# Seven products instead of eight: a Strassen form of the second feed-forward product on eight cores

### What does this kernel compute?

```python
x = x + _layernorm(attn(_layernorm(x), Wq, bq, Wk, bk, Wv, bv, Wo, bo))   # causal softmax attention
# feed-forward, _quantize(W) = clip(round(W / (mean|W| + 1e-5)), -1, 1)
h = relu(einsum('bsd,fd->bsf', _layernorm(x), _quantize(W1)) + b1)
x = x + _layernorm(einsum('bsf,df->bsd', h, _quantize(W2)) + b2)
```

### What was edited?

The second product of tiles 4 to 31 is done over pairs of tiles. With A the two tiles' `h` split in halves of d_ff (A11, A12 of the first tile, A21, A22 of the second) and B the ternary W2 split into quarters, seven products of 16 matmuls each (`ffp`, p = 0 to 6) take the place of eight:

- T1 = B12 - B11, T2 = B22 - T1, T3 = B22 - B12, T4 = B21 - T2, once, by VectorE, exact in fp8.
- S1 = A21 + A22, S2 = S1 - A11, S3 = A11 - A21, S4 = A12 - S2, for every pair, by VectorE, in bf16.
- The products are A11 B11, A12 B21, S2 T2, S1 T1, S3 T3 (T3 stands where B12 was), S4 B22, A22 T4 in that order. Sums over products are formed in PSUM: job p from 2 on takes the bank of job p - 2 once that is evicted, and p = 2, 4, 5, 6 go on adding to it. VectorE makes seven evictions a pair, where there were four.

To make room, ternary W1 is no longer held in SBUF: it is written to DRAM once and streamed for every window through three buffers of 4 slabs. The Wo jobs of the next window (8 jobs) now all come ahead of the first `ffp` of a window, each held back until the norm chain of the tile two before it is done. Wo of tiles 0 to 3 moves to earlier places among the last q and k projections, W2 is made ternary sooner, and window 0 keeps `ff2` as it was.

```diff
-            out.append(("ff2", 4 * w + i // 2, i % 2))
+            if w == 0:
+                out.append(("ff2", i // 2, i % 2))
+            elif i % 4 == 3:
+                out += [("ffp", 2 * w + i // 4, p) for p in range(7)]
...
-            if g == NG - 1 and j in (1, 4, 7, 10):
-                stream += [("wo", j // 3, 0), ("wo", j // 3, 1)]
+            if g == NG - 1 and j in (0, 2, 5, 8):
+                t = (0, 2, 5, 8).index(j)
+                stream += [("wo", t, 0), ("wo", t, 1)]
...
-            return job[1] < state["otr"] and state["batch"] > state["otr_at"][job[1]] + 1
+            return (job[1] < state["otr"] and job[1] < state["ln3"] + 2
+                    and state["batch"] > state["otr_at"][job[1]] + 1)
         if job[0] == "ff1" and job[2] == 0 and (state["ln3"] < 4 * job[1] + 4
                                                 or state["batch"] < state["ln3_at"] + 2):
             return False
-        if job[0] == "ff1" and job[1] == 0:
-            return slabs["quant"] > job[2] + 1
+        if job[0] == "ff1" and job[1:] == (0, 0):
+            return state["w1_at"] is not None and state["batch"] > state["w1_at"] + 2
...
+        if job[0] == "ffp" and job[2] == 1:
+            steps.append(("s4", job[1]))
+        elif job[0] == "ff1" and job[1] > 0 and job[2] == FC - 1:
+            steps.append(("s123", 2 * job[1]))
+        elif job[0] == "ffp" and job[2] == 3 and job[1] % 2 == 0:
+            steps.append(("s123", job[1] + 1))
+        if job[0] == "ff1" and job[2] % 4 == 3:
+            w1load()
...
+        elif job[0] == "ffp" and job[2] >= 5:
+            t = 2 * job[1] + job[2] - 5
+            first, next_ = ("ln4s", t), ("ln4x", t)
...
-                elif slabs["quant"] < 64 and ("gam",) in fjobs and g >= DENSE:
-                    if slabs["quant"] >= 32 and state["keys"]:
+                elif slabs["quant"] < 64 and ("gam",) in fjobs:
+                    if slabs["quant"] >= 32 and g < DENSE or slabs["quant"] >= 56 and ("v", NG - 1, 3, 1) not in fjobs:
                         break
                     slab(steps, "quant")
+                    if slabs["quant"] == 32:
+                        state["w1_at"] = state["batch"]
...
+            if state["w1_at"] is not None and state["batch"] > state["w1_at"] and state["w1load"] < NR:
+                w1load()
+            if slabs["quant"] == 64 and not state["proj"] and state["tsum"] < FH:
+                steps.append(("tsum", state["tsum"]))
+                state["tsum"] += 1
+            elif state["tsum"] == FH and ("ffp", 2, 0) not in fjobs and ("ff1", 1, 0) in fjobs and state["t3"] < FH:
+                for k in range(4):
+                    steps.append(("t3", state["t3"]))
+                    state["t3"] += 1
...
-        s_w1q = sb(st, "s_w1q", [128, FC * 1024], F8)
...
+        s_w1r = [sb(st, f"s_w1r{i}", [128, 4096], F8) for i in range(NR)]
...
+            if job[0] == "ffp" and job[2] >= 2:
+                b = bank_no[i - 2]
+            elif i < tail:
+                b = i % 2
+            else:
+                b = order6[nxt % 6]
+                nxt += 1
+            bank_no.append(b)
+            bank_before.append(user.get(b))
+            user[b] = i
...
+                elif s[0] == "quant" and s[1] < 32 and s[1] % 4 == 3:
+                    j = s[1] // 4
+                    e.wait_ge(v_quant, s[1] + 1)
+                    e.dma_start(d_w1q[j], s_w1r[j % NR][:]).then_inc(m_w1s[j % NR], 16)
+                elif s[0] == "w1load":
+                    n = 8 + s[1]
+                    w1_free(e, n)
+                    e.dma_start(s_w1r[n % NR][:], d_w1q[s[1] % 8]).then_inc(m_w1l[n % NR], 16)
...
+                        elif job[0] == "ffp":
+                            _, u, p = job
+                            if p < 2 and u % 2 == 0:
+                                for fc in (FH * (p + 1) - 2, FH * (p + 1) - 1):
+                                    ev_wait(e, fev[f_no[("ff1", u // 2, fc)]], a_f, v_f)
+                            elif p == 2:
+                                e.wait_ge(v_s2, u - 1)
+                                e.wait_ge(v_t2, FH)
+                            elif p == 3:
+                                e.wait_ge(v_t1, FH)
+                            elif p == 4:
+                                e.wait_ge(v_s3, u - 1)
+                                e.wait_ge(v_t3, FH)
+                            elif p == 5:
+                                e.wait_ge(v_s4, u - 1)
+                            elif p == 6:
+                                e.wait_ge(v_t4, FH)
...
+                            def h(half, t):
+                                return s_hT[:, (half * FH + k) * 512 + (t % 4) * 128:(half * FH + k) * 512 + (t % 4 + 1) * 128]
+                            def w2(half, dh):
+                                return s_w2q[:, (half * FH + k) * 1024 + dh * 512:(half * FH + k) * 1024 + (dh + 1) * 512]
+                            ks, kw = slice(k * 128, (k + 1) * 128), slice(k * 512, (k + 1) * 512)
+                            a = (h(0, 2 * u), h(1, 2 * u), s_s2[:, ks], s_s1[:, ks], h(0, 2 * u + 1), h(1, 2 * u),
+                                 h(1, 2 * u + 1))[p]
+                            b = (w2(0, 0), w2(1, 0), s_t2[:, kw], s_t1[:, kw], w2(0, 1), w2(1, 1), s_t4[:, kw])[p]
+                            m = e.matmul(bank, a, b, start=(k == 0 and p in (0, 1, 3)),
+                                         stop=(k == FH - 1), skip_group_check=True)
...
+                elif s[0] == "tsum":
+                    k = s[1]
+                    ks = slice(k * 512, (k + 1) * 512)
+                    b11, b12 = s_w2q[:, k * 1024:k * 1024 + 512], s_w2q[:, k * 1024 + 512:k * 1024 + 1024]
+                    k2 = FH + k
+                    b21, b22 = s_w2q[:, k2 * 1024:k2 * 1024 + 512], s_w2q[:, k2 * 1024 + 512:k2 * 1024 + 1024]
+                    e.wait_ge(v_quant, 64)
+                    e.tensor_sub(s_t1[:, ks], b12, b11, saturate=False).then_inc(v_t1, 1)
+                    e.wait_ge(v_t1, k + 1)
+                    e.tensor_sub(s_t2[:, ks], b22, s_t1[:, ks], saturate=False).then_inc(v_t2, 1)
+                    e.wait_ge(v_t2, k + 1)
+                    e.tensor_sub(s_t4[:, ks], b21, s_t2[:, ks], saturate=False).then_inc(v_t4, 1)
+                elif s[0] == "t3":
+                    k = s[1]
+                    b12 = s_w2q[:, k * 1024 + 512:k * 1024 + 1024]
+                    e.wait_ge(v_t1, FH)
+                    e.wait_ge(t_f, f_no[("ff2", 3, 1)] + 1)
+                    e.tensor_sub(b12, s_w2q[:, (FH + k) * 1024 + 512:(FH + k) * 1024 + 1024], b12, saturate=False).then_inc(v_t3, 1)
+                elif s[0] == "s123":
+                    u = s[1]
+                    if u == 2:
+                        for k in range(NST):
+                            e.wait_ge(m_stK[k], 16 * len(range(k, n_kq, NST)))
+                    for fc in (FC - 2, FC - 1):
+                        ev_wait(e, fev[f_no[("ff1", u // 2, fc)]], a_f, v_f)
+                    a11, a21, a22 = h_of(0, 2 * u), h_of(0, 2 * u + 1), h_of(1, 2 * u + 1)
+                    s1 = s_s1[:].rearrange("p (k x) -> p k x", k=FH)
+                    s2 = s_s2[:].rearrange("p (k x) -> p k x", k=FH)
+                    if u > 2:
+                        e.wait_ge(t_f, f_no[("ffp", u - 1, 3)] + 1)
+                    e.tensor_add(s1, a21, a22).then_inc(v_s1, 1)
+                    e.wait_ge(v_s1, u - 1)
+                    if u > 2:
+                        e.wait_ge(v_s4, u - 2)
+                    e.tensor_sub(s2, s1, a11).then_inc(v_s2, 1)
+                    e.wait_ge(v_s2, u - 1)
+                    e.tensor_sub(a21, a11, a21).then_inc(v_s3, 1)
+                elif s[0] == "s4":
+                    u = s[1]
+                    a12 = h_of(1, 2 * u)
+                    e.wait_ge(t_f, f_no[("ffp", u, 1)] + 1)
+                    e.wait_ge(v_s2, u - 1)
+                    e.tensor_sub(a12, a12, s_s2[:].rearrange("p (k x) -> p k x", k=FH)).then_inc(v_s4, 1)
...
+                    if job == ("ffp", NT // 2 - 1, 6):
+                        e.wait_ge(v_f, fev[f_no[("ffp", NT // 2 - 1, 4)]][1] + 1)
+                        stats_lo(ln_no[("ln4s", NT - 1)], s_y[(NT - 1) % 2][:, 512:1024])
...
+                            e.wait_ge(v_ln3, t - 1)
...
+                    elif job[0] == "ffp":
+                        _, u, p = job
+                        t = 2 * u + (0, 0, 0, 1, 1, 0, 1)[p]
+                        half = (0, 0, 1, 1, 1, 1, 0)[p]
+                        cols = slice(half * 512, (half + 1) * 512)
+                        dst = s_y[t % 2][:, cols]
+                        if p in (0, 3):
+                            e.wait_ge(m_y[t % 2], 16 * (t // 2))
+                        if p in (0, 2, 3, 6):
+                            e.tensor_add(dst, bank, s_b2[:, cols]).then_inc(v_f, 1)
+                        else:
```

(103 more changed lines are left out.)

### What does the profiler show before the change?

One profiled execution on the slowest core, in us unless ns is written; L12 is line 12 of the kernel. 1 busy time (PEld: TensorE's weight loads), 2 busy tenths in 40 slices (PEclk: granted clock), 3 DMA queues, 4 the chain that ended last, 5 costly groups with the idle time before them and its releaser, 6 DMA issues.

```text
span 2075.7 us, 47642 instructions; the slowest of 8 cores (2050.8 to 2075.7 us)
## 1 busy us (share of the span) xinstructions
PE 1998.7 (96%) x17015; PEld 1011.2 (49%) x17015; DVE 953.2 (46%) x1615; ACT 1357.8 (65%) x1642; POOL 153.5 (7%) x286
## 2 busy tenths in 40 slices
PE   6999999998987999999999999999999999999998
PEld 2434455554443555555555555555555554444443
DVE  4456665556786854334432353235223530624403
ACT  2655887887765787777887787777877864022130
POOL 1110111111111100000000010000000000100000
PEclk9999999999998999999999999999999999999999
DMA  8788999899997555324632373237422740613301
GB/s 276 260 227 223 267 254 251 225 248 230 267 240 204 175 140 158 91 61 128 167 91 55 96 184 104 58 89 168 115 67 60 166 103 11 153 51 81 103 1 72
DMA packets 245779, 307.17 MB, mean 148 GB/s; under 512 B 139825, under 2 KB 166449, under 8 KB 245554
## 3 DMA queue, kind: packets, MB, share of 16 engines
q1 hardware_dynamic: 205170, 157.82, 32.6%
q0 software_dynamic: 40384, 146.30, 22.9%
HBM read 217.29 MB, written 64.23 MB: 136 GB/s over the span
## 4 chain that ended last, share of the span: by engine, by line
PE 88%; issue 4%; ACT 3%; DVE 3%; DMA 2%; ACTq 0%; DVEq 0%; SPq 0%; POOL 0%; POOLq 0%
PE pF L1025 17%; PE pF L1015 17%; PE pS L954 13%; PE pO L974 11%; PE pF L885 6%; PE pS L1015 5%; PE pS L1025 5%; PE pF L1010 4%; PE pF L879 3%; ACT s_PT L1371 3%; PE pS L885 2%; PE pS L879 1%; PE pS L1010 1%; DMA s_gbuf<-w 1%; DMA s_ln3T<-s_ln 1%
## 5 line engine op out<-in xcount | busy, mean ns | idle before, releaser
L1371 ACT ACTIVATE s_PT<-pS,s_cneg 128x1024 bf16<-128x1024 f32 (+3 forms) x1152 | 1137.9, 1039 | 310.2 <-PE pS L954 306.5
L974 PEld LDWEIGHTS pO<-s_kv,s_PT 128*128 128x128 bf16 x8448 | 336.9, 97 | 140.9 <-issue 8.2
L1025 PE MATMUL pF<-s_w2q,s_hT 128*128 128x512 fp8e4 x1600 | 380.5, 380 | 0.8 <-DVE s_z L1222 0.8
L1015 PE MATMUL pF<-s_ln3T,s_w1q 128*128 128x512 bf16 x1520 | 364.6, 381 | 10.9 <-DMA s_ln3T<-s_ln 9.5
L974 PE MATMUL pO<-s_kv,s_PT 128*128 128x65 bf16 x8448 | 353.6, 193 | 3.2 <-DVE s_ot L1170 2.2
L954 PE MATMUL pS<-s_q,s_kv 64*128 64x512 bf16 (+3 forms) x1920 | 292.5, 370 | 10.3 <-ACT s_PT L1371 3.1
L1025 PEld LDWEIGHTS pF<-s_w2q,s_hT 128*128 128x128 bf16 x1600 | 142.1, 98 | 197.1 <-issue 50.3
L1229 DVE TENSOR_SCALAR s_hT<-pF,s_b1T 128x512 bf16<-128x512 f32 x160 | 119.9, 750 | 256.7 <-PE pF L1015 256.1
L1015 PEld LDWEIGHTS pF<-s_ln3T,s_w1q 128*128 128x128 fp8e4 x1520 | 133.7, 98 | 201.8 <-issue 67.4
L1296 ACT ACTIVATE s_rstd<-s_st,s_eps 128x1 f32<-128x1 f32 x128 | 37.6, 294 | 246.2 <-DVE s_st L1050 246.1
L954 PEld LDWEIGHTS pS<-s_q,s_kv 64*128 64x128 bf16 x1920 | 93.8, 93 | 67.7 <-issue 29.0
(11 more groups left out here) (111 smaller groups left out, 1473.1 us busy)
## 6 DMA issues: line engine op xcount, KB each, us to landing
s_kv<-KV SPq DMA_DIRECT2D x288, 260.0 KB, 3.4
s_gbuf<-w POOLq DMA_DIRECT2D x128, 512.0 KB, 6.0
s_xb<-x SPq DMA_DIRECT2D x32, 512.0 KB, 6.0
s_xr<-x POOLq DMA_DIRECT2D x32, 512.0 KB, 6.4
X<-s_z POOLq DMA_DIRECT2D x32, 512.0 KB, 4.3
s_tb<-X POOLq DMA_DIRECT2D x32, 512.0 KB, 5.9
y<-s_y POOLq DMA_DIRECT2D x30, 512.0 KB, 3.0
KV<-s_stV SPq DMA_DIRECT2D x16, 528.0 KB, 6.3
```

Of the source, the lines that this page charges most:

```text
L974: m = e.matmul(pO[par][:, t * 128:t * 128 + 65], s_PT[n % 4][:, par * 512 + t * 128:par * 512 + (t + 1) * 128], kv[:, vo:vo + 65], start=( ...
L1015: m = e.matmul(bank, s_w1q[:, fc * 1024 + k * 128:fc * 1024 + (k + 1) * 128], s_ln3T[:, k * 512:(k + 1) * 512], start=(k == 0), stop=(k == ...
L1025: m = e.matmul(bank, s_hT[:, k * 512 + (t % 4) * 128:k * 512 + (t % 4 + 1) * 128], s_w2q[:, k * 1024 + half * 512:k * 1024 + (half + 1) * ...
L1371: e.activation(hv(s_PT[n % 4][:])[:, :, lo:512], hv(pS[n % 2][:])[:, :, lo:512], AF.Exp, bias=s_cneg[:, pr:pr + 1], scale=0.125).then_inc( ...
```

### How long did it take before?

| what | us |
|---|---|
| time before, median of 3 runs | 2072.49 (2062.14 to 2075.95) |
| the profiled execution's own time | 2077.32 |
| its span, slowest core | 2075.7 |
| TensorE busy with matmuls | 1998.7 (96%) |
| VectorE busy | 953.2 (46%) |
| ScalarE busy | 1357.8 (65%) |

### Did it help?

New time over old: 1.0332, so slower.

| | kernel before | kernel after |
|---|---|---|
| time, median of 4 runs | 2071.49 us (2062.14 to 2075.95) | 2141.17 us (2134.65 to 2183.96) |
| ratio to before | | 1.0332 [1.0284, 1.0381] |
| span of core 3 | 2075.7 us | 2137.8 us |
| matmuls recorded on core 3 | 17015 | 16791 |

The change took its 224 matmuls away and made the kernel 70 us slower. Its last exp starts at 1697.5 us before, so attention lasts to there and not to about 1667 us, and at 1756.3 us after.

A forecast was written before the change was run, and what follows sets the result against it. The prediction took TensorE to bound the kernel where the change acts. Its sum was 2072 - 48 (matmuls) + 20 (Wo tiles after attention) + 8 (attention) + 4 (evictions, y buffers) + 3 (end) = 2059 us, range 2038 to 2082.

The forecast's parts named there:

- 224 matmuls less, 48 us: Second FF product: each of 14 tile pairs falls from 128 to 112 matmuls, at 0.214 us each, 48 us less.
- Four bunched Wo tiles: After attention: four Wo tiles in 13.7 us against 27 us of VectorE work; 10 us lost per window, 20 in all.
- Seven evictions for four, and y buffers wanted again while their store is under way: Tile pairs: more evictions, and y buffers wanted two products later while a store takes 3.0 us; some 4 us more.
- W1 streaming fits into a transfer share of 0.44: Streaming W1 adds 4 MB a window and should fit into a transfer share of 0.44 or less; nothing added.
- 8 us for the same queue in five windows of attention: During attention: VectorE's queue of Wo norms and sums costs perhaps 8 us over five windows.
- The mean of 72 us of 200 for VectorE: In attention: VectorE has room, being busy 71.94 of 200 us.
- 3 us at the end: Kernel's end: two tiles finish one product apart, 3 us more.
- The way to slower: All 14 pairs, also in attention: two-bank jobs wait on VectorE's queue, 3 us each, 2100 us; slower by over 1%: 0.17.
- The sums of `h` that VectorE makes for every pair: VectorE, S1 to S3 ahead of Wo work: estimated 1.2 to 2.3 us each, 3.7 us for three.

### Why was the prediction wrong?

It said 2059 us, within 2038 to 2082; the kernel took 2141.17 us, 3.3% more than before. The main cause is VectorE's in-order queue. The seven products of a pair share two PSUM banks, so TensorE can run only two ahead of an eviction, and these evictions stand behind the norms of Wo tiles that the change had bunched, and behind a transfer that the pairing made late: the load of the X1 rows, the tile's rows after the attention part, which the last norm adds to its result. TensorE waited 31.7 us after attention on core 3, where it had waited for nothing before, and on the median core its clock was halved for 43 us of that stretch (3.6 before). The stretch lost 46 us to the change beside what it saved, on the mean of the cores 35.5 us of standing still and 10.7 us of slower matmuls. Reordering alone, without a matmul or an operation less (X1 rows of a pair loaded together, Wo tiles two and two), took the ratio from 1.0332 to 1.0166, 34 us. The second cause is the traffic of ternary W1: without it the ratio was 1.0272, 12 us less, and the stretch around 600 us in which it hurts (stages 3 and 4 below) was 21 us shorter on the mean of the cores. In sum the prediction gave back 35 of the 48 us saved; in fact 118 us came back.

Stages 0 to 7 below are attention's eight groups of 512 queries, in order; what is filled in beside them, and alone after them, is the feed-forward part.

Point by point:

- **224 matmuls less, 48 us.** Right. 17015 records fell to 16791. After attention, where 200 of them are missing (42.7 us), matmuls ran for 337.2 us on core 3 against 369.7, though slower ones had added 10.7 us: 43 us less at an equal clock. With the X1 rows of a pair loaded together, Wo tiles two and two, no W1 traffic, and the products evicted by ScalarE after attention, the kernel ran at 0.9939 of before, and the stretch after attention took 343.1 us against 378.2; that kernel leaves out some adds after attention too.
- **Four bunched Wo tiles: TensorE runs out of work 21 us after their start, the eviction it needs comes at 30 us, 10 us lost in each of two windows.** Right, in mechanism and size. TensorE ran out after 21.7 us and went on after 30.3, and the two waits were 8.6 and 8.8 us. The slower clock behind a wait was not in the sum: after the first wait 32 matmuls took 9.52 us, where the next 32 took 7.07, another 2.4 us, so a window cost 11 us. Over the whole kernel the time at the lower clock rose from 30.7 to 107.5 us, and this the sum lacked everywhere. The Trainium skill, page "TensorE: Matmul & The Clock Gate", section "HAM oscillation — how this bites in real kernels", counts half of such time as lost; by that rule the 76.8 us more are an estimate of 38 us. The traces agree in kind and give less: matmuls were running in 46 of the 76.8 us, mean of the eight cores, so the clock took about 23 of the 113 us lost, and in the rest TensorE stood still anyway.
- **Seven evictions for four, and y buffers wanted again while their store is under way: 4 us.** This step failed. The prediction looked at the buffers that are written and not at the X1 rows that the last norm reads. The load for a pair's second tile stood behind the first tile's store of y in GpSimd's queue, VectorE waited for it (2.92 us in one case after attention, 4.30 us in one during attention), and an eviction stood behind that wait in VectorE's queue. It made three gaps of 5 us after attention, which shrank to 1.7 to 2.0 us with the load issued earlier, and most of the 13.2 us of waits for evictions of the first FF product from stage 5 on, of which 2.3 us were left. Issuing the load earlier was worth 20 us by itself.
- **W1 streaming fits into a transfer share of 0.44, so it costs nothing.** Failed, because the row was from the wrong stretch (1200 to 1400 us). It holds for later windows: without the traffic, stages 5 to 7 moved by 1.0 us. But W1 is stored and first read near 600 us, where the share was 1.01 already and a load of attention's keys and values (K/V) took 10.5 us to land before, 13.3 after. TensorE's waits for K/V in stages 3 and 4 rose from 1.6 to 23.8 us on the mean of the eight cores (3.0 to 34.0 on core 3), and these stages took 30 us more; without the traffic the waits were 7.5 us and 21 of the 30 us came back.
- **8 us for the same queue in five windows of attention.** Far too small: stages 5 to 7 lost 35 us after allowing for 24 matmuls that left them. The mean of 72 us of 200 for VectorE hid that its work comes in bursts. TensorE's waits there rose from 3.4 to 28.4 us, mean of the cores. The late X1 rows were 14 us of the loss.
- **3 us at the end.** Right: from the start of the last matmul to the end it is 11.1 us, before 8.4.
- **The way to slower** was waits on VectorE's queue of 3 us at every pair, 2100 us. It named the right queue and also fell short, again for lack of the clock, the X1 rows and W1.

The sums of `h` that VectorE makes for every pair cost what was estimated: one took 1.22 us (2048 elements), against an estimate of 1.2 to 2.3. The Trainium skill, page "VectorE: DVE Perf Modes", section "The perf-mode tier table", has 1224 ns for a bf16 `tensor_tensor` of that size from SBUF; the trace agrees.

What stays open: about 13 us after attention, 12 us in stages 5 to 7 and 14 us in stages 3 and 4 even in the kernel with all four edits (all 224 matmuls are missing after attention in its order of Wo tiles). In stage 4 VectorE makes 48 operations on W2 for the sums T (0.69 us each), and 16 more in stage 5; the change also makes W2 ternary sooner and moves the first Wo jobs. That any of this is the remainder was not tried. In stages 5 to 7 TensorE waits for the exp, 8.4 us in the changed kernel and 4.8 us with all four edits, mean of the cores, against 0.0 before; the cause of that stays open too. Nor was it tried whether products spread over more than two banks would carry TensorE past the norms. The sizes are not additive either: the order of the Wo tiles, two and two, was worth nothing alone and 14 us beside the earlier load.

### What carries over to other kernels?

Before work is taken from the engine that bounds, ask how far that engine may run ahead of the engine that frees its buffers, and lay that engine's bursts, not its mean, beside this distance; two banks with a 3.4 us product each bridge little when the other queue holds four tiles' norms, 27 us of work. A reordering that brings two consumers close together also needs their loads close together, so look at which queue issues them and what stands in front. Price new transfers in the stretch where they start, and price every wait of TensorE with the slower matmuls after it.

### What did the runs show of the hardware that was not expected?

- TensorE's clock went to its lower level (1.2 GHz) in or just behind most waits of a few microseconds, but not at each. Around the wait of 8.6 us it was low for 10.2 us in all, 5.0 of them after the matmuls had begun again. Behind a wait of 4.2 us in stage 6 it was low for 3.4 us, and behind one of 2.25 us in stage 5 likewise, while one of 2.37 us in the same stage had no such time behind it.
- Moving an eviction to a mostly idle engine does not free it from the busy one's queue if the idle engine's own list has small steps that wait for the busy one: with the evictions after attention on ScalarE, its small steps took 0.2 to 0.3 us each, and TensorE still waited 7.6 us for a copy that stood behind them.
